# Graph convolution: listed edges through dense count matrices instead of a gather and a spread

## What was changed

The listed part grows from 64 to 80 of 125 rows (1050 tiles at most), so 142 groups of 512 edges and 568 gathers are left. Per source block, and in three phases by the position of the tile in its block (tiles 0 to 7, 8 to 15, 16 to 21), one-hot products of source against destination build a matrix of counts in PSUM, 5, 14 and 10 destination blocks wide. ScalarE copies it out, and one f32 product with the block's y adds it to a sum in PSUM. At the end of each phase that sum is copied, turned and added to y. The near groups get a PSUM accumulator of their own, and VectorE adds it to SBUF per group. Gather indices are read in place, no list of sources goes through DRAM, and the preparation of the list makes and turns three arrays of columns instead of one. If an edge lies outside the windows, the stage repeats in sweeps.

```diff
-    PA = 64
+    PA = 80
+    PHASES = ((0, 8, 0, 5), (8, 8, 2, 14), (16, 6, 11, 10))
+    WIDE_AT = 12
+    WIN, WIN_W = 3, 4
+    STEP = 10
@@ preparation of the list
-                                for r in range(-(-LC // 4)):
-                                    dve.wait_ge(turned_rdy, LIST_AT + r + 1)
...
+                                for a, v in enumerate((list_code, list_dst, list_rel)):
+                                    to = v[:].rearrange("p (c t) -> p c t", c=LC) if a < 2 else v
+                                    for r in range(TURNS_OF):
+                                        m = a * TURNS_OF + r
+                                        dve.wait_ge(turned_rdy, LIST_AT + m + 1)
+                                        n = min(4, LC - r * 4)
+                                        dve.tensor_copy(to[:, r * 4:r * 4 + n, :], ps_rel[:, m % 2, 0:n, :]).then_inc(rel_taken, 1)
@@ gathers
+                        for n in range(NP):
+                            wait_tick(pool, tick, summed, w * SUMS + (max(n - BUFS + 2, 0) + AHEAD))
+                            for k in range(KT):
+                                pool.indirect_dma_start(
+                                    out=rows[:, n % BUFS, k].rearrange("p j c -> p (j c)"), out_offset=None, in_=y_d,
+                                    in_offset=bass.IndirectOffsetOnAxis(ap=src_cols[:, JG + n, k:k + 1], axis=0)
+                                ).then_inc(landed[n % BUFS], 16)
@@ TensorE
-                            for k in range(WIN):
-                                for s in range(3):
-                                    mm = pe.matmul(ps_total[:, ds(slots[j % KT] + k, 1), :].rearrange("p a c -> p (a c)"),
-                                                   lhsT=to_node[:, j % 4, k * P:(k + 1) * P], rhs=got[:, j % 4, s, :],
-                                                   start=False, stop=(s == 2), skip_group_check=True)
...
+                    def build(w, p, t, u):
+                        first_j, tiles, _, slots = PHASES[p]
+                        m = t * STEP + u
+                        start = load(pe, start_tab, m, 1, LISTED)[0]
+                        slot = load(pe, slot_tab, start + first_j, tiles, SLOT_MAX - WIN)
+                        for lo, n in chunks(slots):
+                            zeros(ps_count[:, lo // 4, 0:n * P], n * P)
+                        before = sum(q[1] for q in PHASES[:p]) * NB
+                        for j in range(tiles):
+                            pe.wait_ge(hot_rdy, w * ALL_TILES + m * tiles + (before + j + 1))
+                            for k in range(WIN if first_j + j < WIDE_AT else WIN_W):
+                                mm = pe.matmul(ps_slots[:, ds(slot[j] + k, 1), :].rearrange("p a n -> p (a n)"),
+                                               lhsT=hot[:, u % 2, j, 0:P], rhs=hot[:, u % 2, j, (1 + k) * P:(2 + k) * P],
+                                               start=False, stop=True, skip_group_check=True)
+                        mm.then_inc(built, 1)
...
+                    def times_y(w, p, t, u):
+                        slots = PHASES[p][3]
+                        m = t * STEP + u
+                        before = sum(COPIES[:p]) * NB
+                        for c, (lo, n) in enumerate(chunks(slots)):
+                            pe.wait_ge(copied, w * ALL_COPIES + m * COPIES[p] + (before + c + 1))
+                            h = c // 2 * C
+                            mm = pe.matmul(ps_out[h:h + C, c % 2, 0:n * P], lhsT=y_now[:, u % 2, :], rhs=counted[:, lo * P:(lo + n) * P], start=False, stop=True,
+                                           skip_group_check=True)
+                        return mm
+
+                    def body(p, t, u, pooled, _):
+                        build(w, p, t, u)
+                        if pooled:
+                            pool_group(w, p, t, u)
+                        mm = times_y(w, p, t, u)
+                        mm.then_inc(out_rdy, 1)
@@ VectorE
+                    def hots(w, p, t, u):
+                        first_j, tiles, _, _ = PHASES[p]
+                        m = t * STEP + u
+                        start = load(dve, start_tab, m, 1, LISTED)[0]
+                        dve.wait_ge(built, w * ITERATIONS + m + (p * NB + 1))
+                        for j in range(tiles):
+                            at = start + (first_j + j)
+                            width = (WIN if first_j + j < WIDE_AT else WIN_W) * P
+                            dve.tensor_scalar(hot[:, u % 2, j, 0:P], iota_b[:, 0:P], block_code[:, ds(m, 1)],
+                                              list_code[:, ds(at, 1)], ALU.add, ALU.is_equal)
+                            dve.tensor_scalar(hot[:, u % 2, j, P:P + width], wins_list[:, 0:width],
+                                              rel_cols[:, ds(at, 1)], None, ALU.is_equal).then_inc(hot_rdy, 1)
+
+                    def add_group(w, p, t, u):
+                        n = t * STEP + (u + p * NB)
+                        at = load(dve, window0, n + (JG - 1), 1, NB - 1)[0]
+                        dve.wait_ge(summed, w * SUMS + n + (1 + AHEAD))
+                        dve.wait_ge(added, w * SUMS + n + 1)
+                        dve.tensor_tensor(y_sum[:, ds(at, 2), :], y_sum[:, ds(at, 2), :],
+                                          ps_near[:, 1 - u % 2, 0:2 * C].rearrange("p (j c) -> p j c", j=2), ALU.add).then_inc(added, 1)
@@ ScalarE
+                        act.activation(y_now[:, u % 2, :], y[:, ds(m, 1), :].rearrange("p a c -> p (a c)"), ACT.Copy)
+                        act.wait_ge(built, w * ITERATIONS + m + (p * NB + 3))
+                        for c, (lo, n) in enumerate(chunks(PHASES[p][3])):
+                            act.activation(counted[:, lo * P:(lo + n) * P], ps_count[:, c, 0:n * P], ACT.Copy).then_inc(copied, 1)
```

More of the change, by code:

```diff
@@ L163, in gnn_kernel @@
     BATCH = 8
-    PA = 64
+    PA = 80
     JG = PA * ES // GE
-    assert JG * GE == PA * ES and JG % 8 == 0
-    ITS = (NGD - JG) // 8
+    assert JG * GE == PA * ES
     LISTED = (PA * ES + NB * (P - 1)) // P + 1
[L169 to L175, removed]
+    PHASES = ((0, 8, 0, 5), (8, 8, 2, 14), (16, 6, 11, 10))
+    WIDE_AT = 12
+    NT = sum(n for _, n, _, _ in PHASES)
+    LC = -(-(LISTED + NT) // P)
+    WIN, WIN_W = 3, 4
+    FAR = 2.0 ** 17
+    SLOT_MAX = max(d for _, _, _, d in PHASES)
+    STEP = 10
+    assert NB % STEP == 0 and STEP % 10 == 0
+    NP = NGD - JG
+    assert 2 * NB < NP < 3 * NB
+    V_MAX = -(-LISTED // NT)
+    A_MAX = -(-NB // WIN)
+    Y_SLOTS = WIN * (A_MAX - 1) + SLOT_MAX
+    assert Y_SLOTS >= NB + 1 and max(b + d for _, _, b, d in PHASES) <= Y_SLOTS
+    MAX_SWEEPS = 1 + A_MAX * V_MAX
     B_DST = 30000
@@ L236, in gnn_kernel @@
         const_rdy = sem("const_rdy")
-        landed_y = [sem(f"landed_y{i}") for i in range(8)]
+        landed_y = [sem(f"landed_y{i}") for i in range(6)]
         arena = sb("arena", [P, ARENA], I32)
@@ L1293, in sbl1 @@
                             return st.enter_context(nc.sbuf_tensor(name, shape, dt))
[L1295 to L1303, removed]
+                        listed = arena[:, 0:LIST_COLS].rearrange("p (c e) -> p c e", c=LC)
+                        blk_i = arena[:, LIST_COLS:2 * LIST_COLS].rearrange("p (c e) -> p c e", c=LC)
+                        rel_t, code_t, dst_far, blk_f = (
+                            arena.bitcast(F32)[:, j * LIST_COLS:(j + 1) * LIST_COLS]
+                            .rearrange("p (c e) -> p c e", c=LC) for j in range(2, 6))
+                        no_edge, covered = rel_t, blk_f
+                        assert 6 * LIST_COLS <= ARENA
                         first = sbl1("first", [P, LC])
[L1305 to L1306 removed]
+                        low, top, wide_from, shift = (sbl1(n, [P, LC]) for n in ("low", "top", "wide_from", "shift"))
+                        past_j = sbl1("past_j", [P, 3, LC])
+                        slot_i = sbl1("slot_i", [P, LC], I32)
                         reach = sbl1("reach", [P, 1])
                         sweeps_f = sbl1("sweeps_f", [P, 2])
[L1309 to L1310 removed]
+                        rel_taken = semh("rel_taken")
                         ps_rel = st.enter_context(nc.psum_tensor("ps_rel", [P, 2, 4, P], F32))
                         ps_reach = st.enter_context(nc.psum_tensor("ps_reach", [P, 512], F32))
+                        TURNS_OF = -(-LC // 4)
                         with nc.Block() as block:
@@ L1363, in _ @@
                                                               op0=ALU.mult, op1=ALU.add))
[L1364 to L1367, removed]
@@ L1368, in _ @@
[L1368 to L1372 removed]
+                                dve.sem_inc(to_turn, 1)
@@ new lines, in _ @@
+                                link(dve.tensor_tensor(first[:], first[:], low[:], ALU.max))
+                                link(dve.tensor_tensor(first[:], first[:], top[:], ALU.min))
```

(122 more changed lines are left out.)

320 lines of the change are left out of this document (138 added, 182 removed).

## The program it belongs to

```python
src = jax.random.randint(..., (200000,), 0, 6250)
dst = (6250 * jax.random.uniform(..., (200000,)) ** 2.0).astype(jnp.int32)     # then sorted by dst
...
weight = _gru_cell(h, h, w_ih, w_hh, b_ih, b_hh).reshape(in_dim, out_dim)
row, col = concat([src, loop]), concat([dst, loop])
deg = segment_sum(ones, col); dis = rsqrt(deg)
msg = (x @ weight)[row] * (dis[row] * dis[col])[:, None]
out = segment_sum(msg, col, num_segments=num_nodes)
return relu(out)
```

## Where the time went without the edit

| | before |
|---|---|
| median of the timed executions | 5285.38 us |
| span of the profiled execution | 5900.9 us |
| TensorE busy, share of that span | 4518.9 us, 77% |
| VectorE busy | 3763.9 us, 64% |
| ScalarE busy | 2406.1 us, 41% |
| GpSimd busy | 2851.1 us, 48% |
| last stage, from its first to its last gather product | 4509 to 5849 us |

### One profiled run, no edit

How to read it: one execution, slowest core, us unless ns; L and a number is a source line. 1 busy time by engine, 2 the same in 40 slices (tenths; PEclk the granted TensorE clock), 3 DMA queues, 4 the chain that set the end, 5 groups by cost and what they waited for, 6 DMA issues and landing times. The chain is left out here.

```text
span 5900.9 us, 199689 instructions
## 1 busy us (share of the span) xinstructions
PE 4518.9 (77%) x53517; PEld 3713.5 (63%) x53518; DVE 3763.9 (64%) x11123; ACT 2406.1 (41%) x5659; POOL 2851.1 (48%) x2835
## 2 busy tenths in 40 slices
PE   3666666199999999996799999999974666666664
PEld 0001111098899898986798989999973555555553
DVE  8984887377777777777577777777773333333334
ACT  6201000066666666664466666666650111111111
POOL 0155666245555555552455555555532555555553
PEclk7668887599999999998899999999985766666666
DMA  7999999355555555553555555555531222222221
GB/s 284 404 413 410 413 415 415 109 146 144 145 150 145 145 150 146 144 149 69 143 150 147 146 148 147 148 147 149 147 84 42 50 50 50 50 49 51 50 50 39
DMA packets 489464, 949.05 MB, mean 161 GB/s; under 512 B 146548, under 2 KB 295693, under 8 KB 440209
## 3 DMA queue, kind: packets, MB, share of 16 engines
q1 hardware_dynamic: 397953, 799.51, 41.9%
q0 software_dynamic: 90336, 147.90, 11.2%
q10 hardware_dynamic: 1072, 0.31, 0.0%
HBM read 930.99 MB, written 14.32 MB: 160 GB/s over the span
## 5 line engine op out<-in xcount | busy, mean ns | idle before, releaser
L1486 POOL DMA_INDIRECT rows<-tab_d,stage_idx x1632 | 1611.4, 987 | 1620.2 <-PE ps_p L1532 592.7
L1515 PE MATMUL ps_t<-tab,hot_near 128*128 x8160 | 1146.7, 287 | 55.8 <-issue 27.4
L1868 POOL DMA_INDIRECT tab<-y_d,stage_src x768 | 727.7, 947 | 735.3 <-PE ps_all L1909 276.2
L1515 PEld LDWEIGHTS ps_t<-tab,hot_near 128*128 128x128 f32 x8160 | 1006.5, 193 | 105.5 <-issue 91.5
L1553 PE MATMUL ps_g<-rows,prob 128*128 128x65 f32 x6528 | 846.6, 273 | 171.1 <-issue 97.0
L1553 PEld LDWEIGHTS ps_g<-rows,prob 128*128 128x128 f32 x6528 | 793.8, 192 | 209.6 <-issue 165.7
L595 PE MATMUL ps_gate<-ring,h_sb 128*1 128x512 f32 x3072 | 561.2, 815 | 381.0 <-DMA ring<-w_ih 174.2
L1960 DVE TENSOR_SCALAR to_node<-wins_list,row_all 128x384 bf16<-128x384 bf16 x864 | 262.5, 324 | 865.4 <-remote 440.9
L1579 ACT ACTIVATE prob<-ps_p 128x512 f32<-128x512 f32 x816 | 486.9, 597 | 798.4 <-PE ps_p L1532 653.6
L1669 DVE TENSOR_SCALAR hot_near<-arena,node_code 128x640 f32<-128x640 bf16 x816 | 463.6, 568 | 400.8 <-PE ps_t L1515 254.3
L2022 ACT ACTIVATE arena<-ps_all 128x384 bf16<-128x384 f32 x432 | 211.7, 490 | 1172.3 <-PE ps_all L1896 531.3
(11 more groups left out here) (456 smaller groups left out, 6896.0 us busy)
## 6 DMA issues: line engine op xcount, KB each, us to landing
arena<-lo_d SPq DMA_DIRECT2D x816, 256.0 KB
ring<-w_ih SPq DMA_DIRECT2D x192, 1024.0 KB
ring<-w_hh SPq DMA_DIRECT2D x192, 1024.0 KB
arena<-code_d SPq DMA_DIRECT2D x816, 160.0 KB
arena<-list_lo_d SPq DMA_DIRECT2D x216, 128.0 KB
rows<-tab_d,stage_idx POOLq DMA_INDIRECT x1632
tab<-y_d,stage_src POOLq DMA_INDIRECT x768
rec_d<-arena,row_all POOLq DMA_INDIRECT x294
```

Of the source, the lines that this page charges most:

```text
L1486: pool.indirect_dma_start(out=rows[:, h * 4 + g, k, :], out_offset=None, in_=tab_d[hop], in_offset=bass.IndirectOffsetOnAxis(ap=stage_idx[ ...
L1515: mm = pe.matmul(ps_t[:, k * TW:(k + 1) * TW], lhsT=hot_near[:, p, at0 + b, :], rhs=tab[:, ds(at + b, 1), 0:TW].rearrange("p a c -> p (a c)"),
L1868: pool.indirect_dma_start(out=rows[:, g, k].rearrange("p j c -> p (j c)"), out_offset=None, in_=y_d, in_offset=bass.IndirectOffsetOnAxis(a ...
```

## Forecast, written ahead of the run

TensorE was taken to bound the last stage: its terms made 1050 us, plus 40 for the first phase, 1090 against 1340. Of the 250 gained, 225 were taken: 5285 - 225 + 30 = 5090 us, range 4960 to 5310.

## On the chip

The kernel now needs 4.9% more time.

The changed kernel takes 5542.69 us (median of 4, from 5539.02 to 5546.27) against 5285.04 us before: 1.0489 times as long, with a 95% interval from 1.0477 to 1.0502. That is 258 us slower, where 195 us faster was forecast.

The account below looks back on a forecast made before the run.

Parts of the forecast that it names:

- The last stage was worth 1340 us, 1200 in a timed execution: Last stage before the change: list products run from 4509 to 5849 us in the trace, so worth about 1340 us.
- a tenth shorter: Whole kernel: times without the profiler are a tenth shorter than traced, so 225 us of the 250 gained are taken.
- the forecast stage of 1090 us: Last stage after the change: 1050 us of TensorE work plus 40 us for the first phase, down from 1340 us.
- TensorE sets the pace of the stage before, at a clock of 0.65: Last stage before: TensorE sets the pace without being full, 536 of 800 us busy; GpSimd and VectorE not full either.
- the 660 us of the prediction: Last stage after: GpSimd's 568 gathers take some 660 us and are covered by other work.
- A one-hot product costs 80 ns, 304 us in all: Last stage after, on TensorE: 3800 one-hot products of 128 columns at 80 ns each, 304 us.
- The other terms of TensorE: Last stage after: near products 252 us, f32 products with y 370, zeroing 93, the three phase ends about 30.
- VectorE needs 750 us and is ahead except in the first phase: Last stage after: VectorE needs about 750 us, ahead of TensorE except in the first phase, for which 40 us are added.
- The clock is near full because TensorE is denser: Last stage after: clock near full, against 0.65 before; the way to slower keeps 0.65, stage about 1400 us, kernel 5350 us.
- The list's longer preparation costs 30 us: List preparation, outside the stage's loops: longer, serial on VectorE, with six more turned batches, gives back about 30 us.

## Looking back

### Why the prediction was wrong

The main cause of the outcome: the change gives every one of 3800 one-hot products a place in PSUM of its own, worked out in a register in TensorE's queue just ahead of it. With the place worked out once per tile, 1100 times, and all else as it is, the kernel takes 5206 us instead of 5543. With fixed places and no table loads it takes 5107 us, or 5105 with the places spread over all banks. (In these kernels the counts land in the wrong blocks, but number and size of the products are the same.) The kernel before takes 5285 us, so with one place per tile the change would have been a gain of 79 us, and with fixed places and no table loads one of 178 to 180 us.

Point by point:

- *The last stage was worth 1340 us, 1200 in a timed execution.* This step failed, and it is the largest error. With the loops of the stage left out, the kernel before takes 4305 us, so the stage costs 979 us. The 1340 us came from one traced execution of 5901 us, while the timed ones took 5285 us; a second traced execution took 5281.5 us and had a stage of 973 us. The prediction saw the gap between 5901 and 5285 us and spread it evenly over the kernel, "a tenth shorter". It was not even: of 619 us between the two traces of the kernel before, 368 lie in this stage alone, which is a fifth of the time. Against a stage of 979 us the forecast stage of 1090 us would have meant a loss. Why that one execution was slow stays open.
- *TensorE sets the pace of the stage before, at a clock of 0.65.* This failed with it. In the second trace the clock is 0.88, and GpSimd issues a gather every 1.27 us, of which 0.95 is work, without ever waiting longer than 0.3 us. 768 gathers at that pace are 975 us, the whole stage. So GpSimd set the pace of the stage before, as far as a trace shows it; no run left the gathers alone out. The change leaves 568 gathers, which at that pace need 720 us (an estimate) and not the 660 us of the prediction: they were hidden in the kernel after, but with fixed places, at a stage of 786 us, the near products waited 63 us for them.
- *A one-hot product costs 80 ns, 304 us in all.* This failed: 148 ns, 563.5 us in all. The size was fit for the product as such: with fixed places it took 64 ns, and with one place per tile 69 ns. What the estimate left out, without a reason, is the register instruction ahead of each product. The trace before had shown the mild form: there nine products shared three places.
- *The other terms of TensorE.* The f32 products took 391 us (forecast 370), clearing 93 us (93), and the near products 153 us (252, since their price of 74 ns had been read in the odd execution at a clock of 0.65; in the second trace it was 46 ns). Together 637 us against 715. The sum had no term for the two table loads of each turn: ahead of the clearing products that stand behind them TensorE was idle for 121 us, and with fixed places and no loads for 25. With the one-hot products the groups make 1201 us; they overlap by 117 us where one follows another, and with the 143 us of idle time this is the stage of 1227 us.
- *VectorE needs 750 us and is ahead except in the first phase.* This held: the stage's window has it busy for 711 us, against TensorE's 1084. With the register work gone it is busy for 700 of 786 us, and in the first phase for 238 of 248 us, where it is the limit.
- *The clock is near full because TensorE is denser.* It held in part: 0.90 on average in the stage, and 0.99 with one place per tile, where the near and f32 products took 85 us less than in the kernel after without being changed. The Trainium skill, in "TensorE: Matmul & The Clock Gate", section "What's actually happening", says that TensorE runs at 1.2 GHz unless kept busy, and at 2.4 GHz when it is. The traces agree in the rough alone: the two traces of the stage before have TensorE busy for 67% of the time at a clock of 0.67 and for 81% at 0.88, but the stage after has 88% at 0.90, and with one place per tile 79% at 0.99.
- *The list's longer preparation costs 30 us.* It failed: the two kernels without their last stage take 4305 and 4306 us.

The sum closes. The forecast was 453 us too low: 336 us because the stage before was taken as 1315 us (1090 and the 225 to be gained) instead of 979, 146 us because the stage after takes 1236 and not 1090 us, less 29 us for the preparation.

How the register instruction slows its product can be read from the start times in the trace of the kernel after. The order in TensorE's queue is register instruction, weight load, product. In the median the register instruction starts 23 ns after the product before it, the weight load 104 ns after the register instruction, and the product 7 ns after its weight load: one product every 133 ns within a tile. The first product of a tile, with one more instruction of the queue ahead of it, mostly comes some 220 ns after the one before, which makes the 148 ns of the average. With fixed places the weight load starts 2 ns after the product before has started, and the product follows 54 ns later, every 56 ns. So with fixed places the weight load overlaps the product before its own, and with a register instruction ahead of each it comes late. The clock tells the same: with fixed places the median step from product to product is 56 ns at 2.4 GHz and 107 ns at 1.2 GHz, in the kernel after it is 133 ns at both (110 products of the one and 260 of the other ran at 1.2 GHz), so there the array is not what the products wait for. Why 104 ns pass from a register instruction of 55 ns to the weight load is not shown.

The Trainium skill, in "TensorE: Matmul & The Clock Gate", section "Step-by-step: what each phase is for", says that TensorE pulls weight loads ahead of products in flight. The start times with fixed places agree with it; those of the kernel after show the load no longer ahead. The same page gives about 81 ns for a stream of weight loads and products of 128 columns in its section "Back-to-back issue gap"; the runs with fixed places measured 64 ns, so the measurement goes ahead of it.

### What to carry to other kernels

Before any sum is built on a trace, set its span beside the timed executions; if they differ by a tenth, take the length of the stage by timing the kernel without it, or trace again, and do not scale every stage alike. In a stream of small products on TensorE count the register-held addresses as well as the products: one ahead of every product of 128 columns more than doubled its price, one ahead of every three or four was nearly free. So let several products in a row share a place, or lay the data out so that places are fixed; no run here did either with the counts in the right blocks, so what such a layout costs is open. Count the loads of registers from a table too: 300 of them kept TensorE idle for about 1 us per turn of a block.

### What the runs showed of the hardware that was not expected

- A product of 128 bf16 columns with a fresh 128x128 weight load: 64 ns with a fixed place in PSUM, 69 ns with a register-held place shared by three or four, 148 ns with one of its own. Within a tile the step is 56 ns at 2.4 GHz and 107 ns at 1.2 GHz with fixed places, and 133 ns at either clock with a register instruction ahead of each product. The register instruction itself is listed with 46 to 65 ns.
- Two table loads into TensorE's registers per turn of a block (0.31 and 1.48 us in the queue): 154 us of idle TensorE, about 1.0 us a turn, most of which the profile showed as a wait for VectorE. Without them and 1100 register instructions the kernel was 101 us faster, as other waits came in their place.
- The same kernel, before the change, had one traced execution of 5901 us with a clock of 0.67 in its last stage and one of 5281.5 us with 0.88.
